# Two attentions, an FFN step and experts on one core: three blocks joined into one, and the first loads and statistics cut into parts

**Profiler page.** The page is one execution under the profiler, slowest core; times in us unless marked ns, Lnnn a source line. Parts: engine busy times, 40 slices in busy tenths (PEclk is TensorE's granted clock), DMA queues, the critical chain, the costliest instruction groups (busy, mean ns, idle before and its releaser), DMA issues. The chain is left out here.

```text
span 1311.9 us, 37944 instructions
## 1 busy us (share of the span) xinstructions
PE 1224.1 (93%) x13719; PEld 876.5 (67%) x13719; DVE 925.8 (71%) x2003; ACT 795.9 (61%) x2101; POOL 588.4 (45%) x673
## 2 busy tenths in 40 slices
PE   1799999999999995996999999999999979999996
PEld 0466666666666663444888788878888857777775
DVE  6377667767766774565999999999999955333431
ACT  0577887887788783223878778766666623333332
POOL 3577656665665664303333433353333234333343
PEclk9899999999999998995999999999999989999998
DMA  7100000000000000000000002000000000000000
GB/s 211 22 1 2 0 0 0 0 0 0 0 0 0 0 1 1 0 0 11 12 8 9 10 11 72 3 3 2 0 0 0 1 1 9 9 8 8 8 14 12
DMA packets 22743, 14.75 MB, mean 11 GB/s; under 512 B 6378, under 2 KB 21610, under 8 KB 22540
## 3 DMA queue, kind: packets, MB, share of 16 engines
q1 hardware_dynamic: 22520, 13.75, 3.9%
q10 hardware_dynamic: 148, 0.01, 0.0%
HBM read 11.66 MB, written 2.10 MB: 10 GB/s over the span
## 5 line engine op out<-in xcount | busy, mean ns | idle before, releaser
L690 POOL TENSOR_TENSOR r_norm<-ssm,mhalf 128x24 f32<-128x24 f32 x32 | 134.8, 4214 | 163.0 <-DVE ssm L595 163.0
L1767 POOL TENSOR_TENSOR pair_QX<-pair_qT,own_slots 128x512 f32<-128x512 f32 x64 | 66.6, 1041 | 249.2 <-ACT pair_qT L1579 234.4
L1985 ACT ACTIVATE moe_hid<-psum 128x512 f32<-128x512 f32 x128 | 76.3, 597 | 136.9 <-PE psum L1919 136.9
L1525 PE MATMUL psum<-ident,pair_probs 128*120 128x128 f32 (+1 forms) x1024 | 153.7, 283 | 0.7 <-ACT pair_probs L1594 0.6
L533 ACT ACTIVATE l_probs<-psum,l_n_max 128x248 f32<-128x248 f32 x256 | 117.0, 481 | 57.5 <-DVE l_n_max L613 57.5
L2143 POOL TENSOR_TENSOR moe_acc<-moe_acc,moe_prod 128x512 f32<-128x512 f32 x64 | 81.4, 1272 | 146.6 <-DVE moe_prod L2099 146.6
L1594 ACT ACTIVATE pair_probs<-psum,pair_n_max 128x120 f32<-128x120 f32 (+1 forms) x512 | 137.3, 379 | 11.3 <-DVE pair_n_max L1636 6.0
L1929 PEld LDWEIGHTS psum<-w,moe_hid 128*128 128x128 f32 x1024 | 123.2, 192 | 26.8 <-issue 26.8
L2099 DVE TENSOR_TENSOR moe_prod<-psum,moe_combine 128x512 f32<-128x512 f32 x64 | 44.2, 691 | 135.1 <-PE psum L1929 135.1
L1525 PEld LDWEIGHTS psum<-ident,pair_probs 128*120 128x120 f32 (+1 forms) x1024 | 109.3, 141 | 31.5 <-ACT pair_probs L1594 12.8
L1462 ACT COPY pair_probsT<-psum 120x512 f32<-120x512 f32 (+1 forms) x128 | 78.7, 614 | 84.9 <-PE psum L1525 84.9
(11 more groups left out here) (292 smaller groups left out, 2917.8 us busy)
## 6 DMA issues: line engine op xcount, KB each, us to landing
X<-x_in SPq DMA_DIRECT2D x8, 256.0 KB, 5.4
out_dram<-moe_acc SPq DMA_DIRECT2D x32, 64.0 KB, 1.5
CT<-ctx_in SPq DMA_DIRECT2D x8, 240.0 KB, 5.7
pair_cT<-ctxT_in SPq DMA_DIRECT2D x32, 60.0 KB, 1.8
w<-w_in SPq DMA_DIRECT2D x1, 1024.0 KB, 5.1
wm<-wm_in SPq DMA_DIRECT2D x1, 768.0 KB, 4.5
wp<-wp_in SPq DMA_DIRECT2D x1, 768.0 KB, 6.7
wkv<-wkv_in SPq DMA_DIRECT2D x1, 512.0 KB, 5.1
```

The lines of the kernel that those rows point to most:

```text
L690: pool.tensor_tensor(r_norm[:, :], ssm[:, :], mhalf[:, 0:3 * H], ALU.pow).then_inc(s["norm_inverted"], 1)
L1525: tr = pe.transpose(psum[0:K, 4 + g % 2, j * P:(j + 1) * P], probs[par][:, 4 * g + j, 0:K], ident[:, :])
```

**Old kernel.**

| what | value |
|---|---|
| median of 3 runs | 1313.48 us |
| profiled execution, its own time | 1314.13 us |
| its span in the profile | 1311.9 us |
| busy TensorE / weight loads / VectorE | 1224.1 / 876.5 / 925.8 us |
| busy ScalarE / GpSimd | 795.9 / 588.4 us |
| mean granted TensorE clock | 0.972 |
| 40 to 300 us (8-head attention): TensorE, VectorE, clock | 255.25, 173.99, 0.98 |
| 620 to 1000 us (16-head attentions): TensorE, VectorE, clock | 377.25, 367.92, 1.00 |
| 1060 to 1312 us (experts): TensorE, VectorE, clock | 239.11, 99.62, 0.97 |

**Task.**

```python
# x [32,128,128], ctx_1024 [32,120,128]
x = x + _L0_xattn_ref(ctx_1024, _layernorm(x, axis=-1), mask_BxS2_bk0, ...)
#   8 heads of 64: queries from norm(norm(x)), keys and values from [norm(ctx), norm(norm(x))],
#   q and k l2-normed, mask on the ctx keys, layernorm of the output
x = x + _L0_ffn_ref(_layernorm(x, axis=-1), Wm, Wp, Wc1, Wc2)
#   up to 3 steps of relu(x @ Wm.T * active) @ Wp.T; a router takes the top 512 of 1536
#   channels for the next step and ends the steps where novelty < 0.7
x = x + _L1_xattn_ref(_layernorm(x, axis=-1), ctx_1024, ctx_1024, mask, w_q, w_k, w_v, w_o)
#   16 heads of 8, keys and values from ctx
z = _layernorm(x, axis=-1)
z = z + _mla(_rmsnorm(z, g1), Wq, Wdkv, Wuk, Wuv, Wo)    # 16 heads of 8, causal
z = z + _moe(_rmsnorm(z, g2), gate_w, w1, w2)            # 8 experts of 256, top 2, silu
return x + z
```

**Patch.** Four things are changed. First, the preparing block of the 8-head attention loads and measures only the first group of 4 entries; the other loads are issued, and the other statistics taken, in the main block. Second, the FFN step, the 16-head attentions and the experts become programs that run one behind the other on each engine in one block; the preparing blocks of the attentions and the experts are gone. Third, what they held moves: the joined weights and the experts' index go to the block ahead of the FFN, the attention's moments into the last FFN group, the router's first count and keys into steps -1 and 0 of the attentions, and the experts' moments into step 63 and behind the loop. Fourth, the experts' first input is turned in step 64, ahead of the last products with V, and the last projection is run behind the experts' first three up products. The experts' semaphores for each chunk become one running counter for each kind.

```diff
@@ 8-head attention, preparing block
-                for g in range(NG):
-                    sp.dma_start(X[:, g * GB:(g + 1) * GB, :], ...).then_inc(x_loaded[g], 16)
-                for g in range(NG):
-                    sp.dma_start(CT[0:C, g * GB:(g + 1) * GB, :], ...).then_inc(c_loaded[g], 16)
+                load(sp, 0)
...
+                for b in range(FIRST):
+                    dve.wait_ge(x_loaded[0], 16)
+                    dve.bn_stats(stats6[:, b, :], X[:, b, :]).then_inc(x_stats_taken, 1)
+                dve.wait_ge(x_stats_taken, FIRST)
+                variances_x(dve, slice(0, FIRST), 0)
...
@@ 8-head attention, main block
+                def later_stats(n):
+                    if isinstance(n, int) and n < 0:
+                        some = (slice(FIRST, SECOND), slice(SECOND, B))[n + 2]
+                        if n == -2:
+                            make_keep_row(dve, slice(FIRST, B)).then_inc(s["keep_made"], 1)
+                        for b in range(some.start, some.stop):
+                            dve.wait_ge(x_loaded[b // GB], 16)
+                            dve.bn_stats(stats6[:, b, :], X[:, b, :]).then_inc(x_stats_taken, 1)
...
                 def body(n, par):
                     norm_inputs(n + 2)
+                    later_stats(n)
                     maximum(n, 1)
...
             def _(sp):
+                for g in range(1, NG):
+                    load(sp, g)
                 for tile, src in later_weights:
@@ FFN step: TensorE and VectorE at the last group
+            if next_input:
+                wait(pe, x_added, NG - 1)
+                next_input()
+            turn_back(NG - 1, 6 if next_input else 7)
...
+                if k == 0 and final and next_moments:
+                    next_moments()
             if not first:
                 write_out(g - 1)
+            if final and next_input:
+                next_input()
             pool_out(g)
@@ 16-head attentions, TensorE
                 def body(n, par, k, l1=None):
+                    early = router and isinstance(n, int)
                     turn_group(n - 1, 1 - par, 3, l1)
-                    turn_input(n + 1)
-                    project(n - 2, l1)
+                    if not (early and n == -1):
+                        turn_input(n + 1)
+                    if not (isinstance(n, int) and n == PAIR + 1):
+                        project(n - 2, l1)
                     turn_group(n - 1, 1 - par, 2, l1)
+                    if isinstance(n, int) and n == PAIR:
+                        pe.wait_ge(a_exp_done, PAIR)
+                        moe["turn_first"](pe)
                     project_qkv(n + 1, 1 - par, l1)
+                    if early and n == -1:
+                        ask_router()
...
+                    if early and n == 0:
+                        total_first()
...
                     scores(n + 1, 1 - par, l1)
+                    if early and n == -1:
+                        find_logits()
...
+                if router:
+                    ffn["tensor"](pe, lambda: turn_input(0))
                 run_pair_steps(pe, body)
+                def finish():
+                    project(PAIR - 1, False)
+                    pe.wait_ge(copied[3], PAIR)
+                    pe.wait_ge(projection_added, PAIR)
...
+                moe["tensor"](pe, finish)
@@ 16-head attentions, VectorE
+                if router:
+                    ffn["vector"](dve, lambda: l1_moments(slice(0, EARLY), NG - 2, 0), lambda: copy_input(dve, 0, True))
+                    l1_moments(slice(EARLY, B), NG, 6)
+                    dve.wait_ge(zeroed, ZEROED)
...
+                    if isinstance(n, int) and n == PAIR:
+                        wait(dve, moe_scaled, 1)
+                        moe["norm"](dve, 0)
+                    if isinstance(n, int) and n == PAIR + 1:
+                        moe["choose"](dve, 0)
                     add_projection(n - 2, l1)
...
                     shift_b(n, par, l1)
+                    if early and n == 0:
+                        make_keys()
...
                     max_a(n + 1, 1 - par, l1)
+                    if early and n == -1:
+                        count_logits()
...
+                    if isinstance(n, int) and n == PAIR - 1:
+                        moe_moments(slice(0, B - GB), LAST)
                 run_pair_steps(dve, body)
-                dve.wait_ge(x_stats, PAIR)
+                moe_moments(slice(B - GB, B), LAST + 6)
+                moe["vector"](dve)
@@ experts, TensorE and ScalarE
                 up(g, par, i)
+                if isinstance(g, int) and g == 0 and i == 2:
+                    before_down()
...
-            squash(0)
             body(0, 0)
...
+                if isinstance(g, int) and g == 0 and i == 2:
+                    squash(0)
@@ experts, semaphores
-        hidden = [sem(f"hidden{i}") for i in range(NC_)]
...
+    hidden, activated, expert, weighted, summed = (sem(n) for n in ("hidden", "activated", "expert", "weighted", "summed"))
```

More of the change, by code:

```diff
@@ L304, in l0_attention @@
         outT = sb("outT", [P, 4, P])
-        CHUNK = (B - FIRST) // 4
+        SECOND = 12
+        CHUNK = (B - SECOND) // 4
         def row(T, n):
@@ L753, in sb, with l0_ffn @@
+def l0_ffn(nc, phase, psum, X, X2, XN, stats6, mean, rstd, mhalf, small, ident, ones, weights, router):
+    with ExitStack() as st:
         def sb(name, shape, dt=F32):
@@ new lines, in ffn_programs, with last_in_ring, tensor, turn_back @@
+    all_scales = sem("all_scales")
+    rstd = scales[0] if scales else None
+    def last_in_ring(f, size):
+        return (f - size, 0) if f >= size else (max(c for c in range(chunks) if c % size == f % size), 1)
+    def tensor(pe, next_input=None):
+        def turn_back(g, bank=7):
+            wait(pe, out_copied, g + 1)
+            if bank == 7:
+                wait(pe, x_added, g)
+            for b in range(GB):
+                tr = pe.transpose(psum[:, bank, b * P:(b + 1) * P], yT[:, b * P:(b + 1) * P], ident[:, :])
+            tr.then_inc(out_turned, 1)
+        def up(g, f):
+            before, back = last_in_ring(f, ring)
+            wait(pe, activated[before], g + 1 - back)
+            pe.matmul(psum[:, f % ring, :], wm[:, f * P:(f + 1) * P], zT[:, :], start=True, stop=True).then_inc(hidden[f], 1)
+        def down(g, f):
+            wait(pe, activated[f], g + 1)
+            if f == 0:
+                wait(pe, out_copied, g)
+                wait(pe, out_summed, g)
+            pe.matmul(psum[:, 4, :], wp[:, f, :], hT[f % 4][:, :], start=(f == 0), stop=(f == chunks - 1)).then_inc(multiplied[f], 1)
+        def turn_in(g):
+            wait(pe, in_ready, g + 1)
+            wait(pe, in_copied, g)
+            for b in range(GB):
+                tr = pe.transpose(psum[:, 6, b * P:(b + 1) * P], zn[:, b, :], ident[:, :])
+            tr.then_inc(in_turned, 1)
+        def body(g, first=False, final=False):
+            wait(pe, in_copied, g + 1)
+            up(g, 0)
+            up(g, 1)
+            if not first:
+                turn_back(g - 1)
+            for f in range(chunks):
+                if f + 2 < chunks:
+                    up(g, f + 2)
+                if f == chunks - 2 and not final:
+                    turn_in(g + 1)
+                down(g, f)
+        with where_not_done(pe, done):
+            turn_in(0)
+            body(0, first=True)
+            with pe.Fori(0, NG - 2) as i:
+                body(i + 1)
+            body(NG - 1, final=True)
+            if next_input:
+                wait(pe, x_added, NG - 1)
+                next_input()
+            turn_back(NG - 1, 6 if next_input else 7)
@@ new lines, in scalar, with copy_in, body @@
+    def scalar(act):
+        def copy_in(g):
+            wait(act, in_turned, g + 1)
+            wait(act, hidden[chunks - 1], g)
+            act.copy(zT[:, :], psum[:, 6, :]).then_inc(in_copied, 1)
+        def body(g, final=False):
+            if maskT is None:
+                for f in range(0, chunks, 2):
+                    wait(act, hidden[f], g + 1)
+                    before, back = last_in_ring(f, 4)
+                    wait(act, multiplied[before], g + 1 - back)
+                    act.activation(hT[f % 4][:, :], psum[:, f % ring, :], ACT.Relu).then_inc(activated[f], 1)
+            if not final:
+                copy_in(g + 1)
+            wait(act, multiplied[chunks - 1], g + 1)
+            wait(act, out_turned, g)
+            wait(act, out_summed, g)
+            act.copy(yT[:, :], psum[:, 4, :]).then_inc(out_copied, 1)
+        with where_not_done(act, done):
+            copy_in(0)
+            body(0)
+            with act.Fori(0, NG - 2) as i:
+                body(i + 1)
+            body(NG - 1, final=True)
@@ new lines, in attentions16, with _ @@
+        z_done, z_taken, logits_done, counted_first, totalled_first, search_step, search_ready = (
```

(137 more changed lines are left out.)

1049 lines of the change are left out of this document (461 added, 588 removed).

**Forecast.** The prediction took TensorE to bound the steady stretches; start 14, FFN seam 9 and experts' seam 8.5, less 0.5, gave 31 us off 1313.5, hence 1282.5. It predicted 1283 us, 8 times in 10 between 1275 and 1294.

**After the run.** The kernel now needs 2.6% less time.

The changed kernel takes 1280.18 us (median of 4 runs, 1279.32 to 1280.42) against 1314.06 us for the kernel before on the same chip (1313.0 to 1315.41). The ratio is 0.9739, with a 95% interval from 0.9725 to 0.9754. The forecast was 1283 us, between 1275 and 1294.

The account below looks back on a forecast made before the run.

Parts of the forecast that it names:

- steady stretches: From 620 to 1000 us, TensorE busy 377 of 380 us at full clock, VectorE 368; the change leaves that work alone.
- Start: Kernel start: first transposition at about 12 us instead of 27.4, deferred statistics costing about 1 us; 14 us gained.
- The block ahead of the FFN: Block before the FFN step: it gets the joined weights, which costs about 0.5 us.
- FFN to attentions: Seam after the FFN: first maximum near 594.5 us instead of 608.4, 14 us; less some 4.5 us router work, about 9.
- Attentions to experts: Seam before the experts: down products start near 1059.5 us instead of 1070.0, 10.5 us; less some 2 for moments, about 8.5.
- The strongest way to the other side: Attention's 377 us: TensorE granted 0.9 rather than 1.00 clock, 38 us come back, about 1320 us; chance of slower 0.02.

**Why the prediction was right, and which terms were off.**

The main cause of the 33.9 us, as medians, is idle time of TensorE at three places where the engines used to fill their pipelines from nothing. TensorE's busy time went from 1224.1 to 1221.2 us and its idle time from 87.8 to 57.7. Each place was undone alone. With all loads and statistics ahead of the first attention again, the old start, the kernel took 1293.3 us, with a meeting of the engines put back between FFN and attentions 1286.6 us, and with one put back ahead of the experts, norm and turning behind it, 1287.7 us, against 1280.2 us for the whole change. These three costs, 13.1, 6.4 and 7.5 us, add up to 27.0 us. The chip of these three runs was the faster one, by 1.1 us for the kernel before; with that added to each cost they are 30.4 us. The rest, 3.5 to 6.9 us, is left for the work of the preparing block ahead of the attentions, which no run put back. In the traces 7.3 us of its seam are left when only the meeting is put back.

- The forecast said that the steady stretches are left alone. That held. Steps 1 to 63 of the 16-head attentions took 427.9 us before and 428.4 us after.
- Start, forecast as 14 us: the traces give 12.8 us, with about 1 us of doubt, made of two errors that partly cancel. The first transposition came 17.0 us earlier and not 15.4, as it began at 10.4 us where I had estimated 12. The deferred statistics gave back 4.2 us and not 1 us, which is the mis-sized term of this step. I had counted an idle time of 10 us on VectorE in each of the first two steps as room; in the kernel before it was 10.4 and 11.0 us. In the first it sufficed: VectorE still idled 1.35 us ahead of the sum of squares, and nothing was lost. In the second the queries' and keys' copies waited behind the statistics, TensorE waited 1.92 us for the keys' copy, and 1.7 us were lost; the step after lost another 2.1 us. In both, GpSimd's long multiplication held an instruction of VectorE: 2.61 us for a sum that takes 0.41 us or less in its neighbours, and 2.47 us for a copy that takes 0.29. With the old start the losses were gone. That these two collisions are the whole of them was not tried by itself.
- The block ahead of the FFN, forecast to cost 0.5 us more: its first transposition came 6.4 us behind the attention's last statistics before and 6.5 us after, 0.1 us.
- FFN to attentions, forecast as 14 us for the seam less some 4.5 us for the router's first count and keys, hence 9: measured 15.2 us less 1.1 us in the first step and 0.5 us in the 62 others, 13.7 us together. The seam was sized well. The 4.5 us were the mis-sized term. I took VectorE for full because it is busy for 368 of 380 us in the steady state, but from the first maximum to that of step 1 it was busy only 4.46 of 7.40 us before the change. With the moved work it was busy 8.19 of 8.48 us, so most of that work fell into waits.
- Attentions to experts, forecast as 10.5 us less 2 us for the moments, 8.5: measured 6.7 us. From the last group of products of the attention to the first down product it now took 5.9 us for 17.3, so 11.4 us less, more than the 10.5. The moments were sized well. In two kernels where they alone stand ahead of the last products with V, these began 9.0 us behind VectorE's row maxima of the last step, step 63, for 7.5 us before the change, hence 1.5 us. What the forecast put at nothing are two terms. The norm and the turning of the experts' input, ahead of these products, put them off by another 1.8 us. And as TensorE's granted clock fell behind its wait of 2.7 us to the lower of its two levels, the products took 3.6 us for 1.95, which put off their last group by 1.5 us. In the profiled execution of the kernel that loads and measures everything first again, the same wait did not bring the clock down, and the way from those maxima to the first down product was 1.7 us shorter (17.95 for 19.62).
- The order in that last step but one: I first blamed the turning ahead of these products; moving it behind them alone brought nothing (1281.6 us). Moving, besides, the norm on VectorE behind the addition that those products wait for gave 1278.2 us, and 1.9 us by the trace; 1.7 of them are the clock, by the comparison with that other kernel in which it stayed at its upper level too, and 0.3 the order.
- The strongest way to the other side was a lower clock in the long stretch without rests. It did not come: the granted clock between 592 and 973 us is 1.00, as it was from 620 to 1000 us before the change. Its price was also worked out too low: 377 us of work at 0.9 of the clock are 42 us longer, not 38. Over the span the granted clock rose from 0.972 to 0.981; from 592 to 620 us, the filling of the attentions before, it had been 0.54.

The sum was 31 us and the measured gain 33.9 us by the medians, 33.0 us by the spans. That it came so near is in part luck: the attentions' seam was 4.7 us better than forecast, and start and experts' seam were 1.2 and 1.8 us worse.

**What to carry to other kernels.**

A meeting of the engines can cost far more than the meeting. Here it was 6.4 us between FFN and attentions and 7.5 us ahead of the experts, where VectorE's own wait at the meeting is 1.46 us. The rest is a chain through four engines that fills step by step behind it, with TensorE at its lower clock. Run phases back to back on each engine, and let the next phase's first input be made while the last one drains. When work is moved into such a seam, look at the order on every engine: what a waiting engine needs next has to stand ahead of the new work, and an idle time of ten microseconds on an engine is only room up to the point where another engine needs its next result.

**What the runs showed of the hardware.**

VectorE was held by GpSimd. In the changed kernel's timeline, a sum of two small tiles of statistics and a copy each lasted until GpSimd's long multiplication had ended:

```profile
27.04 2.76 POOL L722 TENSOR_TENSOR qkn<-qk,r_norm 128x1536 f32<-128x1536 f32 x1
27.23 2.61 DVE L932 TENSOR_TENSOR small<-stats 128x20 f32<-128x20 f32 x1
...
43.72 2.76 POOL L722 TENSOR_TENSOR qkn<-qk,r_norm 128x1536 f32<-128x1536 f32 x1
...
44.16 2.47 DVE L648 COPY r_wide<-l_r_sums 128x256 f32<-128x256 f32 x1
```

The sum ended at 29.84 us, the multiplication at 29.80; the copy at 46.63 us, the multiplication at 46.48. The Trainium skill, GPSIMD Engine Reference, section Specifications, says that GpSimd's interfaces to SBUF are shared with VectorE and contend with VectorE instructions that have two SBUF inputs or run in a 2-port mode. This case's trace agrees for the sum, which has two such inputs, with 2.61 us for 0.41 us and less.

TensorE waited 2.70 us for the norm of the experts' input, and the clock behind that wait was not the same each time. In the changed kernel the four transpositions right behind it still took 0.63 us at a granted clock of 1.00; from 1027.8 to 1029.5 us the clock was 0.51, and eight products with V took 0.66 us instead of 0.43. With a meeting put back after the FFN it fell likewise, to 0.50. In the kernel that loads and measures everything ahead of the first attention again, TensorE did the same work in nearly the same times ahead of a wait of 2.70 us, but the clock stayed at 1.00 and the eight products took 0.43 us. With waits of 1.49 and 1.50 us at the same place, in two other kernels, it stayed as well.

The table load of ScalarE ahead of the first Silu took 1.28 us in every trace here. The Trainium skill, ScalarE: Activation LUTs, section What ACT_TABLE_LOAD costs, gives about 1283 ns for it, and the trace agrees. In the changed kernel it ends at 1029.89 us, and the first Silu waits for its up product until 1033.39, so that the load costs nothing that the trace shows.
